# Field-pair products of a recommendation tower: near sums in groups of six, row transposes placed behind sums, buffers resized

### What does this kernel compute?

```python
e = jnp.stack([tbl_f[ids[:, f]] for f in range(40)], axis=1)      # 2048 x 40 x 64
p, q = e[:, rowidx], e[:, colidx]                                # the 780 pairs i < j
z = jnp.einsum('bie,fie,bif->bi', p, param, q)                   # param: 64 x 780 x 64
h = jnp.concatenate([z, dense_ctx], axis=1)                      # 780 + 16 columns
h = jnp.maximum(h @ W_top1 + b_top1, 0.0)
h = jnp.maximum(h @ W_top2 + b_top2, 0.0)
y = h @ W_top3
```

### Which lines change?

Sums take six near steps instead of four, the near products have 11 places instead of 8, gathered rows 4 slots instead of 6, and near weights 3 instead of 4. The packed input of the first layer (`z_pack`) holds two chunks in turn instead of all four, so its dense part is loaded by chunk. A row transpose that has at least eight steps to spare is put off to the next step at which a sum (or a layer) stands and no other transpose does; early ones of the first chunk stay. The extra far sums of VectorE stand at sums that have such a transpose, or that come over 11 steps behind the last of them, instead of at every second sum.

```diff
--- before.py
+++ after.py
@@ -53,7 +53,7 @@
 FAR_AT = [{b: n for n, (kind, b) in enumerate(order) if kind == "far"} for order in ORDER]
 
 
-GROUP, LAG, FAR_LAG = 4, 2, 2
+GROUP, LAG, FAR_LAG = 6, 2, 2
 ZT = 64
 NZ = -(-2 * NR // ZT)
 LAST_Z = 2 * NR // ZT * ZT
@@ -65,7 +65,7 @@
 PER_GRAN = GRAN // P
 NW = -(-NR // PER_GRAN)
 
-G_SLOTS, W_SLOTS, F_SLOTS, T_SLOTS, R_SLOTS, B_SLOTS = 6, 4, 3, 3, 8, 3
+G_SLOTS, W_SLOTS, F_SLOTS, T_SLOTS, R_SLOTS, B_SLOTS = 4, 3, 3, 3, 11, 3
 TWICE = 8
 PIECES = H1 // P + H2 // P + 1
 
@@ -97,6 +97,45 @@
 GROUPS = [(first, min(first + GROUP, NR)) for first in range(0, NR, GROUP)]
 
 
+def q_place(c, k):
+    return c % 2 * TWICE + k if k < TWICE else TWICE + k
+
+
+
+TURN_AT, LAYER_AT = 4, (8, 12, 16)
+
+
+def _transposes():
+
+
+    at = {}
+    for c in range(CHUNKS):
+        if c == 0:
+            first = [k * (k - 1) // 2 + k // 4 for k in range(KP)]
+            wanted = [(0, 0, 0), (0, 0, 1)] + [(first[k] + max(0, k - 2), 0, k + 1) for k in range(1, 9)]
+            wanted += [(42 + 8 * (k - 10), 0, k) for k in range(10, KP)]
+        else:
+            wanted = [(4 + 5 * (k - TWICE) if k < 13 else 30 + 8 * (k - 13), c, k) for k in range(TWICE, KP)]
+        if c + 1 < CHUNKS:
+            wanted += [(126 + 8 * k if c == 0 else 100 + 10 * k, c + 1, k) for k in range(TWICE)]
+        ends = sorted({due(c, end - 1) for _, end in GROUPS} | set(LAYER_AT if c else ()))
+        for n, tc, tk in wanted:
+            free = [e for e in ends if e >= n and (c, e) not in at]
+            needed = NEAR_AT[tc][min(r for r in range(NR) if tk in STEPS[r])] if tc == c else NS
+            if (c > 0 or n >= 42) and free[0] <= needed - 8:
+                n = free[0]
+            at.setdefault((c, n), []).append((tc, tk))
+    return at
+
+
+TURNED = _transposes()
+
+
+def transposes_before(c, n):
+    return TURNED.get((c, n), [])
+
+
+
 
 
 VECTOR_AT = {}
@@ -104,11 +143,11 @@
     for _b, (_k, _t) in enumerate(FAR):
         if _k <= 8 if _c == 0 else _b < 7:
             VECTOR_AT[_c, _b] = FAR_AT[_c][_b] + 2
-    for _first, _end in GROUPS[1::2]:
-        _n = due(_c, _end - 1)
+    _at = 0
+    for _n in sorted({due(_c, _end - 1) for _, _end in GROUPS} & set(range(NS))):
         _made = [_b for _b in range(NB) if FAR_AT[_c][_b] <= _n - 2 and (_c, _b) not in VECTOR_AT]
-        if _made and FAR_AT[_c][_made[-1]] > _n - 6:
-            VECTOR_AT[_c, _made[-1]] = _n
+        if (TURNED.get((_c, _n)) or _n > _at + 11) and _made and FAR_AT[_c][_made[-1]] > _n - 6:
+            VECTOR_AT[_c, _made[-1]] = _at = _n
 
 
 def by_vector(c, b):
@@ -124,32 +163,9 @@
         VECTOR_ADDED[_c, _b] = VECTOR_ADDED.get(_last, 0) + _v
         SCALAR_ADDED[_c, _b] = SCALAR_ADDED.get(_last, 0) + (not _v)
 
-def q_place(c, k):
-    return c % 2 * TWICE + k if k < TWICE else TWICE + k
-
-
-def transposes_before(c, n):
-
-    out = []
-    if c == 0:
-        first = [k * (k - 1) // 2 + k // 4 for k in range(KP)]
-        if n == 0:
-            out += [(0, 0), (0, 1)]
-        for k in range(1, 9):
-            if n == first[k] + max(0, k - 2):
-                out.append((0, k + 1))
-        out += [(0, k) for k in range(10, KP) if n == 42 + 8 * (k - 10)]
-    else:
-        out += [(c, k) for k in range(TWICE, KP) if n == (4 + 5 * (k - TWICE) if k < 13 else 32 + 8 * (k - 13))]
-    if c + 1 < CHUNKS:
-        out += [(c + 1, k) for k in range(TWICE) if n == (126 + 8 * k if c == 0 else 100 + 10 * k)]
-    return out
-
-
 
 
 SLOT_OF, TURN_SLOT, PIECE_SLOT, FREED = {}, {}, {}, []
-TURN_AT, LAYER_AT = 4, (8, 12, 16)
 
 
 def _slots():
@@ -204,7 +220,7 @@
         far_product = sb("far_product", [P, B_SLOTS, 2, B])
         zb = sb("zb", [P, ROWT, NZF * P])
         z = sb("z", [P, NZALL - 1, B])
-        z_pack = sb("z_pack", [P, CHUNKS, B])
+        z_pack = sb("z_pack", [P, 2, B])
         w1_sb = sb("w1_sb", [P, NZALL, H1])
         w2_sb = sb("w2_sb", [P, H1 // P, H2])
         w3_sb = sb("w3_sb", [P, H2 // P, 32])
@@ -223,7 +239,7 @@
         ids_in = sem("ids_in")
         more_ids_in = sem("more_ids_in")
         layers_in = sem("layers_in")
-        dense_in = sem("dense_in")
+        dense_in = [sem("dense_in0"), sem("dense_in1")]
         packed = sem("packed")
         y_out = sem("y_out")
         ident_ready = sem("ident_ready")
@@ -281,9 +297,16 @@
             for use in range(F_SLOTS):
                 load_far_weights(use)
             sp.dma_start(ids_sb[:, ROWT:, :], by_row[:, ROWT:, :]).then_inc(more_ids_in, 16)
-            for m in range(H1 // P):
-                sp.dma_start(z_pack[32 * m + LAST_ROWS:32 * m + LAST_ROWS + DENSE, :, :],
-                             dense_t.rearrange("d (c b) -> d c b", b=B)).then_inc(dense_in, 16)
+
+            def load_dense(c):
+                if c >= 2:
+                    sp.wait_ge(layer_ps, (c - 2) * PIECES + H1 // P)
+                for m in range(H1 // P):
+                    sp.dma_start(z_pack[32 * m + LAST_ROWS:32 * m + LAST_ROWS + DENSE, c % 2, :],
+                                 dense_t[:, c * B:(c + 1) * B]).then_inc(dense_in[c % 2], 16)
+
+            load_dense(0)
+            load_dense(1)
             sp.dma_start(w1_sb[:], w1).then_inc(layers_in, 16)
             sp.dma_start(b1_sb[:], b1).then_inc(layers_in, 16)
             sp.dma_start(w2_sb[:], w2).then_inc(layers_in, 16)
@@ -294,13 +317,15 @@
                 for m in range(H1 // P):
                     for grp in range(3):
                         to = 32 * m + grp * LAST_ROWS // 3
-                        sp.dma_start(z_pack[to:to + LAST_ROWS // 3, c, :],
+                        sp.dma_start(z_pack[to:to + LAST_ROWS // 3, c % 2, :],
                                      z_last[32 * grp:32 * grp + LAST_ROWS // 3, :]).then_inc(packed, 16)
 
             for c in range(CHUNKS):
                 for n, (kind, i) in enumerate(ORDER[c]):
                     if c > 0 and n == 2:
                         pack(c - 1)
+                    if 1 <= c < CHUNKS - 1 and n == 40:
+                        load_dense(c + 1)
                     if kind == "near" and (i % PER_GRAN == PER_GRAN - 1 or i == NR - 1):
                         use = c * NW + i // PER_GRAN + W_SLOTS
                         if use < CHUNKS * NW:
@@ -595,7 +620,7 @@
 
             def layer1(c):
                 pe.wait_ge(layers_in, 80)
-                pe.wait_ge(dense_in, 16 * (H1 // P))
+                pe.wait_ge(dense_in[c % 2], 16 * (H1 // P) * (c // 2 + 1))
                 pe.wait_ge(z_ready, (c + 1) * NZ)
                 pe.wait_ge(far_ready, c + 1)
                 wait_slot(PIECE_SLOT[c, 0])
@@ -607,7 +632,7 @@
                     for m in range(H1 // P):
                         rows_used = slice(32 * m, 32 * m + LAST_ROWS + DENSE)
                         last = nc.tensor.matmul(piece_bank(c, m), w1_sb[rows_used, NZALL - 1, m * P:(m + 1) * P],
-                                                z_pack[rows_used, c, :], start=not tail, stop=tail)
+                                                z_pack[rows_used, c % 2, :], start=not tail, stop=tail)
                         if tail:
                             last.then_inc(layer_ps, 1)
 
```

### Where does the old version spend its time?

One profiled execution on the slowest core, in us unless ns is written; L12 is line 12 of the kernel. 1 busy time (PEld: TensorE's weight loads), 2 busy tenths in 40 slices (PEclk: granted clock), 3 DMA queues, 4 the chain that ended last, 5 costly groups with the idle time before them and its releaser, 6 DMA issues.

```text
span 1256.5 us, 20582 instructions
## 1 busy us (share of the span) xinstructions
PE 1182.4 (94%) x6000; PEld 411.1 (33%) x6000; DVE 996.7 (79%) x874; ACT 763.5 (61%) x5493; POOL 604.7 (48%) x646
## 2 busy tenths in 40 slices
PE   0577999999999999999999999999999999999998
PEld 0222333333333333333333333333334333333333
DVE  0299999998827999999945999999971999999970
ACT  0101985545712898988622598989821489888841
POOL 7777777777726777525224777715422620000000
PEclk9889999999999999999999999999999999999999
DMA  7122333232312333212211333322211221111000
GB/s 218 26 68 60 78 78 78 69 77 69 88 29 57 78 78 77 68 47 68 76 29 41 78 78 77 78 56 68 71 51 26 57 62 51 51 59 52 18 2 2
DMA packets 42944, 78.41 MB, mean 62 GB/s; under 512 B 15168, under 2 KB 15184, under 8 KB 42640
## 3 DMA queue, kind: packets, MB, share of 16 engines
q1 hardware_dynamic: 22320, 56.08, 15.0%
q0 software_dynamic: 20480, 21.01, 8.4%
q10 hardware_dynamic: 32, 0.01, 0.0%
HBM read 76.65 MB, written 0.01 MB: 61 GB/s over the span
## 4 chain that ended last, share of the span: by engine, by line
PE 87%; POOL 4%; issue 4%; DVE 4%; DMA 1%; SPq 1%; ACT 0%; DVEq 0%
PE t_ps L555 36%; PE z_ps L581 18%; PE t_ps L569 17%; PE t_ps L618 7%; PE x_ps L532 3%; POOL near_rows L338 2%; PE t_ps L631 2%; DVE far_product L492 2%; POOL rows L342 2%; PE t_ps L548 1%; DVE product L477 1%; PE t_ps L556 1%; DVE zb L501 1%; SPq L297 1%; PE t_ps L570 0%
## 5 line engine op out<-in xcount | busy, mean ns | idle before, releaser
L477 DVE TENSOR_TENSOR product<-t_ps,q 128x1024 f32<-128x1024 f32 x504 | 597.6, 1217 | 135.5 <-PE t_ps L556 134.8
L381 ACT ACTIVATE far_product<-far_product 128x64 f32<-128x64 f32 x2640 | 631.9, 242 | 112.1 <-DVE far_product L492 110.3
L342 POOL DMA_INDIRECT rows<-tbl,ids_sb x512 | 483.1, 944 | 370.4 <-PE x_ps L532 220.4
L555 PE MATMUL t_ps<-q,w 64*128 64x512 f32 x1008 | 520.3, 620 | 11.7 <-DVE far_product L492 6.7
L556 PE MATMUL t_ps<-q,w 64*128 64x512 f32 x1008 | 521.9, 621 | 0.0
L381 ACT ACTIVATION_READ_ACCUMULATOR far_product<-far_product 128x1 f32 x2640 | 497.0, 188 | 0.0
L492 DVE TENSOR_TENSOR far_product<-t_ps,near_rows 128x1024 f32<-128x1024 f32 x256 | 310.9, 1215 | 78.3 <-PE t_ps L570 78.3
L569 PE MATMUL t_ps<-wf,q 64*128 64x512 f32 x512 | 273.8, 616 | 7.3 <-DVE far_product L492 3.7
L570 PE MATMUL t_ps<-wf,q 64*128 64x512 f32 x512 | 274.5, 618 | 0.0
L555 PEld LDWEIGHTS t_ps<-q,w 64*128 64x128 f32 x1008 | 166.9, 187 | 305.4 <-issue 162.9
L581 PE MATMUL z_ps<-product,ones 128*32 128x512 f32 x2096 | 254.8, 599 | 0.0
(11 more groups left out here) (39 smaller groups left out, 304.8 us busy)
## 6 DMA issues: line engine op xcount, KB each, us to landing
w<-w_steps SPq DMA_DIRECT2D x68, 512.0 KB, 3.6
wf<-w_far SPq DMA_DIRECT2D x64, 256.0 KB
rows<-tbl,ids_sb POOLq DMA_INDIRECT x512
near_rows<-tbl,ids_sb POOLq DMA_INDIRECT x128
w_sb<-w SPq DMA_DIRECT2D x1, 1792.0 KB, 12.2
z_pack<-h SPq DMA_DIRECT2D x48, 8.0 KB
z_pack<-dense_t SPq DMA_DIRECT2D x4, 128.0 KB, 7.3
w_sb<-w SPq DMA_DIRECT2D x1, 512.0 KB, 12.5
```

The costliest lines, as they stand in the source:

```text
L342: nc.gpsimd.indirect_dma_start(rows[:, s, t, h * E:(h + 1) * E], None, tables[f], bass.IndirectOffsetOnAxis(idx, axis=0)).then_inc(rows_in ...
L381: last = nc.scalar.activation(products[:, j, :], products[:, j, :], ACT.Copy, accum_out=sums[:, j:j + 1])
L477: nc.vector.tensor_tensor(product[:, count % R_SLOTS, :, :], t_ps[:, SLOT_OF[c, n] % T_SLOTS, :, :], by, ALU.mult)\
L555: nc.tensor.matmul(out[:, 0, :], ws[0:64, :], x[0:64], start=True, stop=True)
```

### How long did it take before?

| | before |
|---|---|
| median of three runs | 1257.35 us (1256.76 to 1259.05) |
| profiled execution, its own time | 1258.27 us |
| its span in the trace | 1256.5 us |
| TensorE (PE) busy | 1182.4 us, 94% |
| VectorE (DVE) busy | 996.7 us, 79% |
| ScalarE (ACT) busy | 763.5 us, 61% |
| GpSimd (POOL) busy | 604.7 us, 48% |
| granted TensorE clock, mean | 0.995 |

### Did it help?

Run time went up by 5.6%.

| | before | after |
|---|---|---|
| median | 1257.21 us (1256.76 to 1259.05, 4 runs) | 1328.62 us (1326.81 to 1328.94, 4 runs) |
| ratio | 1 | 1.0562, 95% interval 1.0544 to 1.058 |
| far sums made by VectorE | 91 | 106 |
| mean granted TensorE clock | 0.995 | 0.984 |

What follows compares the result with a forecast made beforehand. TensorE was taken to bound the kernel where the change acts. Groups (14.5 us) and transposes (18 us) made some 32 us, of which about 23 us were taken, giving 1234 us, range 1220 to 1250 us.

Steps and rivals of the forecast that it cites:

- The step that named the limit: Where the change acts, TensorE bounds the kernel: busy 99.4 us of a settled 100, VectorE 93.6 us.
- 9 of its 32 us: Some 32 us saved on TensorE's path, about 23 taken: VectorE limits many groups; layers and start gain little.
- The sign of the transposes: Row transposes moved behind sums: 0.3 us less for each of perhaps 60, 18 us saved.
- The term of the groups: Near sums of six instead of four: 44 fewer groups at 0.33 us beside their work, 14.5 us saved.
- The rival that the prediction named: At sums with turns, 3.3 us on three product banks runs VectorE dry; time near 1270 us; slower given 0.11.
- The late rows that it joined to this: At bunched turns, four gathered row slots come late; part of the rival's time near 1270 us.

### Why the prediction of 1234 us was wrong

The prediction gave 1234 us, in a range of 1220 to 1250; the kernel took 1328.62 us.

**The main cause was not in the prediction at all.** Sums of six do not divide a block of 32 near steps, whose sums fill one PSUM bank that ScalarE has to copy before the next block may begin. At near steps 32, 64 and 128 of a chunk a sum therefore begins a new block half-way. At near step 32 of chunk 1 ScalarE, which works in order, waits 5.85 us for that sum, VectorE 6.99 us for copies that stand behind it, and TensorE 3.14 us for a bank, and the granted clock falls to 0.50, its lower level of 1.2 GHz, for a short while. With groups cut where blocks end (transposes and far sums then follow the new group ends by the change's own rule), the time fell from 1328.62 to 1292.86 us: 36 of the 71 us. Most of that lies at near step 32; the straddling sum at near step 64 cost only some 1.0 us more than its neighbours. Moving the copy in ScalarE's order instead gave nothing (1330.76 us), since the wait only went over to TensorE, 5.51 us inside the sum. A diff that changes one size has to be read against every size that it used to divide; that was to be had from the code.

**The step that named the limit failed.** It read TensorE's 99.4 us of 100 as proof that TensorE was the limit, and booked each switch that TensorE is spared as time off the end. But those busy times stretch over waits for banks: two of the last three weight loads ahead of a sum stood for 0.74 us each until VectorE had finished a product, while TensorE's matmuls counted as busy. TensorE is ahead of VectorE, 0.86 us a step against 1.13 us, until three pairs of banks are full, and then goes at VectorE's pace: just ahead of a sum its products start 1.0 to 1.2 us apart. What costs time is the gap in VectorE's products when TensorE leaves for a sum. The prediction did take 9 of its 32 us off, in part because VectorE would be the limit in many groups, but it set nine products and one far sum, 11.3 us, against TensorE's 11.1 us, as if the two ran side by side without a gap. In the changed kernel nine steps with a sum of six and a transpose took 12.54 us (863.59 to 876.13), nine products of 1.13 us and a gap of 2.37 us.

The Trainium skill ("Perfetto Trace Analysis", Identifying the Most-Contended Engine) warns that matmul busy share is not a good measure of how close TensorE is to its roofline; this trace agrees, with 99% busy at products that start up to 1.2 us apart where 0.86 us was possible. The Trainium skill ("Perfetto Trace Analysis", Optimization Strategy) also says that a gap which keeps repeating can mean too few buffers; here one stands at every sum, but no run had more banks, so that this is the cause is not shown. The Trainium skill ("PSUM — Partial Sum Buffer", Specifications (TRN2)) gives a partition eight banks of 512 values, and this kernel's three pairs, its sums and its transposes take all eight.

**The sign of the transposes was wrong.** The prediction took 18 us off for transposes behind sums. A lone transpose between products was mostly hidden, with a gap of 0 to 0.5 us in the kernel before, since VectorE had full banks to work on. Behind a sum it lengthens the very stretch that VectorE cannot bridge: the gap went from 1.76 to 2.35 us, by 0.59 us, as long as the transpose itself (0.58 us, where the prediction had added 0.45 us). Put behind sums in the kernel before, with nothing else changed, they cost 12 us (1270.34 us); put back in the changed kernel they gave 18 us (1311.11 us), and with groups cut as well 23 us (1270.26 us against 1292.86 us).

**The term of the groups came to nothing.** It gave 14.5 us for 44 fewer switches of 0.33 us. TensorE did spend less: the sum of six took 2.72 us, 0.14 us beside its six rounds of 0.43 us. But VectorE's gap grew with it. At a sum without a transpose or a far sum VectorE stood idle for 0.82 us with four near steps and for 1.68 us with six, 0.86 us more: the two further rounds of 0.43 us in full. By gaps, in the last chunk, that is 0.9 to 1.1 us against 1.76 to 1.86 us, or about 0.25 and 0.3 us for each near step, so fewer and longer sums left VectorE no less to wait for. From step 60 of chunk 1 to its end, with groups cut and transposes back, everything beyond 1.13 us a product added up to 27.5 us, against 26.6 us before, where the term had 3.6 us a chunk less.

**What held.** The rival that the prediction named, VectorE run dry by a sum and a transpose of 3.3 us on three pairs of banks, was the mechanism of this second loss, the one that stays where no sum straddles a block; its price of about 1270 us was too low even then (1292.86 us with groups cut). The late rows that it joined to this were not seen: TensorE's waits for gathered rows went from 8.1 to 6.5 us.

**What stays open.** With groups cut and transposes back the kernel is still 12 us above the one before. By the starts of VectorE's products 5 us of it lie in the first chunk and some 2 to 3 us in each other. The 15 further far sums of VectorE are not the whole of it: in the last chunk VectorE makes 21 instead of 20, and that chunk is 3.2 us longer (295.1 us against 291.9 us); and a sum of six without a transpose leaves about the same gap, 1.76 to 1.86 us, with a far sum of VectorE or without. That points to the groups of six themselves, but it is argued, not shown: groups of six were not tried with the old buffers and far sums, and the smaller buffers were not tried alone.

### What carries over to other kernels?

Where one engine fills a few buffers and another empties them more slowly, look at the gaps in the slower one's stream, not at the busy share of the faster: here work that the faster one did between products was nearly free as long as it was shorter than what was buffered (a lone transpose), and cost its full length beyond (0.86 us for two more rounds of a sum). So spread side work over the stretches where buffers are full, and don't bunch it, even where bunching saves switches. When a group size changes, go through every size that it used to divide; here a bank's block of 32, a single bank and an engine that works in order made one remainder cost 36 us.

### What did the runs show of the hardware?

TensorE's wait of 3.14 us was followed by half products 0.90 us apart instead of 0.43, at a granted clock of 0.50, and in the run that moved ScalarE's copy a wait of 5.51 us was followed by a sum whose second part took 3.64 us instead of 1.93, again at 0.50. After a wait of 0.82 us inside a sum the next part took 1.93 us, as ever. So each of the two longer stalls cost more than its own length, since TensorE was needed at once and went on at half the clock.
